# Decoder layer: the absolute sums of the feed-forward weights move from VectorE to ScalarE

### What is the reference?

```python
def ternary_quant(w):
    s = jnp.mean(jnp.abs(w))
    q = jnp.clip(jnp.round(w / s), -1.0, 1.0) * s
    return w + jax.lax.stop_gradient(q - w)

attn1 = jax.nn.softmax(jnp.einsum('bhqd,bhkd->bhqk', q1, k1) / scale, axis=-1)
attn2 = jax.nn.softmax(jnp.einsum('bhqd,bhkd->bhqk', q2, k2) / scale, axis=-1)
out = jnp.einsum('bhqk,bhkd->bhqd', attn1 - lam * attn2, v)
...
w1q = ternary_quant(w1)
w3q = ternary_quant(w3)
w2q = ternary_quant(w2)
g = jax.nn.silu(jnp.einsum('bsd,hd->bsh', x, w1q)) * jnp.einsum('bsd,hd->bsh', x, w3q)
return jnp.einsum('bsh,dh->bsd', g, w2q)
```

### What was edited?

The three reductions of a step leave VectorE's program. In the same slots ScalarE runs an activation `Abs` over the chunk, which overwrites it in place with its absolute values and accumulates their sum into `w_sums`. The sums of the first chunk, before the steps, stay with VectorE.

```diff
@@ ScalarE, step @@
                         act.activation(pair[:, 2 * k:2 * k + 2, second, :], ps_g[:].rearrange("p (c s) -> p c s", c=2),
                                        ACT.Copy, scale=t["ctx_scal"][:, 0:1]).then_inc(yT_ready, 1)
+                    if now["project"] and slot in SUM_SLOTS:
+                        k = SUM_SLOTS.index(slot)
+                        act.wait_ge(chunk_loaded, (n + 1) * 16)
+                        act.activation(w_chunk[:, k, :], w_chunk[:, k, :], ACT.Abs, accum_out=t["w_sums"][:, n, k:k + 1]).then_inc(chunk_summed, 1)
                     if now["project"] and slot in X_HI_SLOTS:
                         split_x(n + 1, par, X_HI_SLOTS.index(slot))
@@ VectorE, step @@
-                    if now["project"] and slot in SUM_SLOTS:
-                        k = SUM_SLOTS.index(slot)
-                        dve.wait_ge(chunk_loaded, (n + 1) * 16)
-                        dve.tensor_reduce(t["w_sums"][:, ds(n, 1), k:k + 1], w_chunk[:, k:k + 1, :].unsqueeze(1), AX, ALU.add,
-                                          apply_absolute_value=True).then_inc(chunk_summed, 1)
```

### Where does the old version spend its time?

How to read it: one execution, slowest core, us unless ns; L and a number is a source line. 1 busy time by engine, 2 the same in 40 slices (tenths; PEclk the granted TensorE clock), 3 DMA queues, 4 the chain that set the end, 5 groups by cost and what they waited for, 6 DMA issues and landing times. The chain is left out here.

```text
span 1077.0 us, 20382 instructions
## 1 busy us (share of the span) xinstructions
PE 944.0 (88%) x7237; PEld 653.4 (61%) x7237; DVE 793.0 (74%) x1454; ACT 596.0 (55%) x1677; POOL 440.2 (41%) x802
## 2 busy tenths in 40 slices
PE   0777898989999998976758899999999999999995
PEld 0646676767776777653434566666666666666673
DVE  7888889898989898997665567657576665757554
ACT  0546878888888888887547764322332332333121
POOL 0001123232323232323147845847567484746420
PEclk9988999999999999998779999999999999999998
DMA  9689566666766656573049764435544543454000
GB/s 360 193 180 167 99 121 126 118 128 119 138 120 126 131 110 135 107 147 95 20 152 247 215 178 119 115 97 128 136 119 114 127 128 85 119 144 113 21 10 30
DMA packets 70869, 138.34 MB, mean 128 GB/s; under 512 B 5008, under 2 KB 41936, under 8 KB 65392
## 3 DMA queue, kind: packets, MB, share of 16 engines
q1 hardware_dynamic: 70768, 137.04, 54.3%
HBM read 103.38 MB, written 16.86 MB: 112 GB/s over the span
## 5 line engine op out<-in xcount | busy, mean ns | idle before, releaser
L575 ACT ACTIVATE probs<-ps_s,neg_bias 128x256 f32<-128x256 f32 x512 | 235.6, 473 | 73.6 <-DVE neg_bias L787 72.8
L1176 PE MATMUL ps_c<-w_qkv,prod_hi 128*128 128x512 f16 (+3 forms) x1024 | 216.7, 302 | 14.2 <-DVE gated L1390 7.8
L1325 POOL TENSOR_TENSOR prod_lo<-prod,prod_hi 128x1024 f16<-128x1024 f32 x64 | 140.0, 2192 | 147.0 <-ACT prod_hi L1259 120.8
L779 DVE TENSOR_REDUCE row_max<-ps_s 128x4 f32<-128x1024 f32 x128 | 156.2, 1220 | 48.8 <-PE ps_s L383 48.1
L394 PE MATMUL ps_p<-x_halves,w_qkv 128*128 128x256 f16 x1344 | 160.8, 277 | 11.4 <-DVE qk L793 11.4
L1219 PE MATMUL ps_h<-y_hi,w_qkv 128*128 128x256 f16 x704 | 158.4, 273 | 0.0
L1219 PE MATMUL ps_h<-y_lo,w_qkv 128*128 128x256 f16 x704 | 158.4, 273 | 0.0
L394 PEld LDWEIGHTS ps_p<-x_halves,w_qkv 128*128 128x128 f16 x1344 | 132.9, 99 | 31.6 <-DVE qk L793 13.9
L1176 PE MATMUL ps_c<-w_qkv,prod_lo 128*128 128x512 f16 (+3 forms) x512 | 148.0, 302 | 0.0
L1176 PEld LDWEIGHTS ps_c<-w_qkv,prod_hi 128*128 128x128 f16 x1024 | 99.4, 99 | 77.7 <-issue 13.4
L1427 DVE SCALAR_TENSOR_TENSOR g<-h,ffn_scal,ps_h 128x256 f32<-128x256 f32 x88 | 41.9, 477 | 133.2 <-ACT h L1290 133.2
(11 more groups left out here) (203 smaller groups left out, 1681.8 us busy)
## 6 DMA issues: line engine op xcount, KB each, us to landing
stack<-qk SPq DMA_DIRECT2D x84, 256.0 KB, 5.9
x_halves<-in_ctx_gate SPq DMA_DIRECT2D x16, 1024.0 KB, 9.2
xT<-in_ctx_gate SPq DMA_DIRECT2D x16, 1024.0 KB, 7.1
w_chunk<-in_wffn SPq DMA_DIRECT2D x8, 1056.0 KB, 10.4
toeplitz<-filt_halves_dram SPq DMA_DIRECT2D x8, 1024.0 KB
w_qkv<-toeplitz SPq DMA_DIRECT2D x32, 256.0 KB, 4.6
late_pieces<-in_wpieces SPq DMA_DIRECT2D x7, 768.0 KB, 5.8
stack<-in_xT SPq DMA_DIRECT2D x4, 1024.0 KB, 9.2
```

Of the source, the lines that this page charges most:

```text
L575: ins = act.activation(probs[:, slot % 4, w, s, :], ps_s[:, 2 * (slot % 2) + w, s, :], ACT.Exp, bias=neg_bias[:, slot % 2, w, s:s + 1], sc ...
L779: dve.tensor_reduce(row_max[:, hp], ps_s[:, 2 * hp:2 * hp + 2], AX, ALU.max).then_inc(max_done, 1)
L1176: ins = pe.matmul(ps_c[:, n % 2, mb * P:D], x[:, h % 2, cols].rearrange("p g i j -> p (g i j)"), toep[:, h % TOEP_SLOTS, half, 0:D - mb * ...
L1325: pool.tensor_tensor(prod_lo[:, h % 2, at], prod[:, h % 2, at], prod_hi[:, h % 2, at], ALU.subtract).then_inc(lo_ready, 1)
```

### How fast was the old version?

| | before |
|---|---|
| median of 3 runs | 1081.09 us (1077.63 to 1081.28) |
| profiled execution | 1078.76 us, span 1077.0 us |
| TensorE busy | 944.0 us (88%) |
| VectorE busy | 793.0 us (74%) |
| ScalarE busy | 596.0 us (55%) |
| GpSimd busy | 440.2 us (41%) |

### What happened to the run time?

Run time stayed within half a per cent, down by 0.49%.

The kernel became slightly faster: 1074.7 us (median of 7 runs, 1072.9 to 1076.83) against 1081.09 us (7 runs, 1077.08 to 1082.51); the ratio is 0.9951, 95% interval 0.9934 to 0.9968. In a second comparison on another occasion it was 0.9952 (0.9933 to 0.9971). The profiled execution of the kernel after took 1074.77 us, its span is 1073.0 us, 4.0 us less than before.

The account below looks back on a forecast made before the run. The prediction took the attention stage as a ring of nearly full TensorE, VectorE and ScalarE; with only ScalarE's 0.25 us counted in each of 7 steps, 1.75 us slower, it forecast 1083 us, range 1076 to 1090 us.

Parts of the forecast that it names:

- What was added to ScalarE: Attention stage, 21 activations over 704 columns: 0.72 us each plus 0.20 us accumulator read, so 0.92 us per sum.
- table load: ScalarE in the attention stage: copy and exponential already alternate there, so no table load was expected.
- VectorE's relief put at nothing in all seven steps: Attention steps: 0.87 us saved per slot gives an earlier row maximum, counted as no gain in any step.
- The sum: Whole attention stage: 0.25 us per step times 7, 1.75 us slower, 0.2%, hardly to be measured.
- In a later step the relief of VectorE isn't used: Steps with sums: the row maximum comes earlier by VectorE's 0.87 us, but ScalarE isn't free to use it.
- the sum of slot 10 was absorbed: Slot 10: an assumption that the two slots behind it hide the sum; otherwise 7 x 0.92 us more, about 1089 us.
- the prediction's reason: Slots with sums: ScalarE is not free to use the earlier row maximum, so VectorE's 0.87 us brings nothing.
- ScalarE's extra costs 0.25 us in each step: After slot 13: ScalarE idled 0.67 us, so 0.25 us sticks out, delaying the transposed copy TensorE waits for.
- TensorE's wait of 1.00 us for the low halves of q and k: Once a step: lighter VectorE might end this wait, 7 x 1.0 us less 1.75 us, about 1076 us; faster 0.18.
- Behind the attention stage nothing changes: Rest of the kernel after the attention stage: no change in time claimed.

### Why was the prediction wrong?

The prediction said 1083 us, 0.2% slower, with a range of 1076 to 1090 us; measured were 1074.7 us, 0.49% faster (ratio 0.9934 to 0.9968).

The main cause of the measured outcome is a pair of effects in the attention stage. It works in eight steps of 16 slots; the first seven hold the moved sums, in slots 8, 10 and 13. In the first step VectorE was what the other engines waited for, and its relief counts. In the six later steps its relief counts for nothing, but the work added to ScalarE delays a subtraction on GpSimd that had stood in the way of `neg_bias`, VectorE's product of 4 columns for which the exponentials wait. A kernel with these two effects alone (the first step's three sums on ScalarE, and in the later steps one added wait that holds the subtraction back) took 1075.1 us, ratio 0.9961 (0.9943 to 0.9978), beside 0.9952 (0.9933 to 0.9971) for the whole change on the same occasion.

By the traces the first step is the larger: from the row maximum of slot 8 to its end it takes 27.47 to 27.48 us in all four traces with its sums on ScalarE and 29.20 to 30.80 us in the four with them on VectorE, and the step behind it pays about 0.35 us of this back. The six later steps together are 1.62 us shorter, this payment included. 3.14 + 1.62 = 4.76 us, 0.44% of 1081 us, lies within the measured interval. How the time of the whole kernel is shared between the two wasn't shown (see what stays open).

- **What was added to ScalarE: about right.** The prediction took 0.92 us for a sum with its read. The rows show 0.829 and 0.228 us, but they overlap each other and their neighbours: the next exponentials start 0.77 to 0.79 us after the sum begins in slots 10 and 13, and 0.94 us after it in slot 8, where `neg_bias` comes late. Nor was there a table load, as forecast.
- **VectorE's relief put at nothing in all seven steps: wrong for the first, and the step that failed most.** The sum was 7 times what one later step showed. In the first step VectorE also takes the maxima of a second input, the context, 1.21 us each, and works out their scale, and it ran without idle time from the sum into the next row maximum. The step became 3.14 us shorter. In three of the four traces with the sums on VectorE TensorE's granted clock between 110 and 120 us was 0.83; in the kernel before four transposes there took 1.06 instead of 0.60 us. In the fourth it was 1.00, and there the stretch lasted 29.20 us. So about 1.7 us (29.20 less 27.48) can be put down to the moved work by itself and about 1.4 us (30.62 less 29.20) to the clock that fell along with it; this split rests on one trace. Of the 1.7 us the sums of slots 8 and 10 brought 0.3 us (18.25 less 17.96) and the stretch behind the row maximum of slot 13 the other 1.4 us, in which `neg_bias` took 0.16 instead of 0.66 us. So even in the first step up to 0.5 us may belong to GpSimd's subtraction and not to VectorE's relief.
- **In a later step the relief of VectorE isn't used: right.** With only the sum of slot 13 moved, a later step took 56.88 us, as before (56.90). From the row maximum of slot 8 to that of slot 13 it took 17.69 us with the change and 17.68 us before, so the sum of slot 10 was absorbed, as the prediction assumed. In slot 9 the row maximum did come 0.49 us earlier, but the exponentials did not. `neg_bias` met GpSimd's subtraction at its start, lasted 0.67 us instead of 0.18 us and ended 0.03 us before the exponentials began; and ScalarE's read of the sum ended only 0.02 us before them, so ScalarE wasn't free either, which is the prediction's reason. The two aren't separated here. The rows of the subtraction, of `neg_bias`, of the read and of the exponentials in the kernel after:

```profile
272.58 0.67 POOL L713 TENSOR_TENSOR o_lo<-o_whole,o_hi 128x256 f16<-128x256 f32 x1 [2.86 <-ACT o_hi L602]
272.61 0.67 DVE L791 TENSOR_TENSOR neg_bias<-row_max,neg_score_scale 128x4 f32<-128x4 f32 x1
273.06 0.23 ACT L621 ACTIVATION_READ_ACCUMULATOR w_chunk<-w_chunk 128x1 f32 x1
...
273.31 0.47 ACT L575 ACTIVATE probs<-ps_s,neg_bias 128x256 f32<-128x256 f32 x1
```

- **ScalarE's extra costs 0.25 us in each step: wrong in sign.** TensorE's wait for the copied transposes behind slot 14 stayed at 1.49 us (1.48 before). A later step became 0.33 us shorter, because ScalarE's delay has a use: GpSimd's subtraction waits for ScalarE's copy, and starting 0.32 us later it no longer overlaps VectorE's `neg_bias`, which then takes 0.16 instead of 0.52 us. All of the 0.33 us lies behind the row maximum of slot 13 (10.02 instead of 10.37 us up to the next step). With that one subtraction made to wait and no work moved, a later step took 56.52 us instead of 56.90 us. Set against the 56.57 us of the change, what the sums cost a later step is about 0.05 us by this estimate, not 0.25 us. The prediction named TensorE's wait of 1.00 us for the low halves of q and k as the way to a faster kernel. That wait did fall, to 0.33 us, but because VectorE's `neg_bias` and GpSimd's subtraction no longer meet, and not by a lighter VectorE. That its figure for this way, 1076 us, lies near the measured 1074.7 us is luck: it took 7 times 1.00 us from there and had no gain special to the first step.
- **Behind the attention stage nothing changes: right as far as the traces go.** From the last row maximum to the end the kernels before and after took 555.6 and 556.0 us.

The Trainium skill, "SBUF — State Buffer", section "Who interferes with whom", states that a VectorE instruction with two inputs in SBUF contends with a GpSimd instruction that reads SBUF, and that the one issued first holds the shared port to its end. The traces agree: VectorE's product of two 4-column tiles takes 0.16 us alone, 0.52 us when GpSimd's subtraction of 0.67 us began 0.17 us ahead of it, and 0.67 us when it began 0.03 us ahead.

What stays open: with the first step's sums alone on ScalarE the time was 1078.22 us, ratio 0.9997 (0.9982 to 1.0012), though the first step was 3.14 us shorter in its trace. That interval allows a gain of at most 1.9 us. So the 2.8 us by the traces (3.14 us less the 0.35 us paid back) were not confirmed in the time; the 1.7 us of the moved work without the clock, less 0.35 us, would fit. The trace of that kernel lost 2.67 us again in the last step, which no change touches. In all eight traces the last step took 50.17 to 53.16 us. In the two in which it took 50.17 and 50.18 us the granted clock from 470 to 480 us was 1.00, in the other six 0.67 to 0.94, though not in the order of their lengths. The rows of the kernels before and after:

```profile
470.00:480.00 10.00, 7.04 (x48) 4.54 (x48) 9.20 (x27) 9.70 (x38) 3.11 (x8) 1.00 0.96 171
```
```profile
470.00:480.00 10.00, 6.86 (x45) 4.41 (x43) 7.18 (x21) 7.33 (x27) 2.91 (x9) 0.67 0.99 234
```

(Kernel before, then kernel after.) The time at which a kernel reaches the last step doesn't decide it alone: two kernels came to it at 466.6 us and took 50.18 and 51.96 us. Whether the rest is chance, one trace of each kernel can't tell. The stretch ahead of the first moved sum, where nothing changes either, varied from 97.22 to 100.03 us. The two halves alone (0.9997 for the first step's sums, 0.9988 for those of the later steps) add up to 0.15%, the whole is 0.49%. Part of that distance is the measurement's width. The halves were also measured on another chip and occasion than the second comparison of the change, each against its own runs of the kernel before; the change wasn't measured beside them, and the rest wasn't settled.

### What carries over to other kernels?

Look at every kind of step, not at one in the steady state: here moved work shortened the trace most in the step in which its old engine has extra duties (3.1 us in one step, 1.6 us in six others), though the time of the kernel with that step's work alone moved did not confirm it. Where several nearly full engines wait for each other in a circle, check which small VectorE instructions with two SBUF inputs lie beside GpSimd instructions in the timeline; a duration that differs between slots (0.16, 0.52 and 0.67 us for the same 4 columns) is the sign, and one wait that reorders them can bring as much in such a step as moving work (56.52 and 56.57 us, against 56.90 us). A delay on an engine off the path can also be a gain, if what it holds back was in the way.

### What did the runs show of the hardware?

- A 4-column product on VectorE took 0.16 us alone; beside GpSimd it ended within 0.02 us of the end of the GpSimd subtraction that it met (0.52 and 0.67 us).
- ScalarE's absolute value of 704 columns in place took 0.829 us and its accumulator read 0.228 us, and together they held the next instruction back by 0.77 to 0.79 us only, where it had nothing else to wait for.
- One unchanged last step of about 50 us varied by 3 us between traces, and TensorE's granted clock in 10 us of it from 0.67 to 1.00.
- In the first step TensorE's idle time of 1.95 us was followed by matmuls at 1.2 GHz, and one of 1.67 us was not; but an idle time of 1.87 us at the same place was followed by either. The same 16 matmuls behind it took 1.69 us in one trace (granted clock 0.83 from 110 to 120 us) and 1.07 us in another (1.00), so the length of the idle time alone doesn't decide:

```profile
109.95 1.69 PE L456 MATMUL ps_o<-mixedT,v 128*32 128x256 f32 x16 [1.87 <-ACT mixedT L590]
```
```profile
110.43 1.07 PE L456 MATMUL ps_o<-mixedT,v 128*32 128x256 f32 x16 [1.87 <-ACT mixedT L590]
```

(The kernel with only the sum of slot 13 moved, then the one with the sums of the later steps moved.)
